# Unread matmuls in the front stages, a sequence half of 2304 rows, and weight casts issued at other steps

### Which function is being tuned?

```python
# x: [4, 4096, 1024]; the second stage reads it as it is, batch by batch here
x = x + outer_attention(layernorm(x))   # 16 heads; keys and values are 64 summaries, each a mean of 64 rows
h0 = layernorm(x)
x2 = h0
for l in range(2):                      # two layers, 8 heads of 64, window 512
    h = shift_token(x2)                 # upper 512 features come from the row before
    q, k, v = split(h @ wqkv[l])        # 1024 -> 3 * 512; q, k l2-normed, scaled, rotated
    x2 = x2 + local_attention(q, k, v) @ wo[l]       # each query sees itself and the 512 rows before
    h = layernorm(shift_token(x2))
    a, g = split(h @ w1[l] + b1[l])     # 1024 -> 2 * 2730
    x2 = x2 + (a * gelu(g)) @ w2[l] + b2[l]
x = x + x2
```

### What does the change do?

- Two of the four outer weights are cast at row steps 29 and 31 in place of 16 and 23, and one at 12 in place of 9.
- New steps `dm` put unread matmuls on TensorE: 32 of 128 columns at each of the row steps 26 to 30, 6 of 512 columns after each of the last group's five `kx`, 2 after each of its eight `kn`, and 1 or 2 in each slot of `b_part(-1)`.
- The eight casts of `w1` of layer 0: four in the outer stage (before: three), two between the projections (before: five), two among the first attention units. The first five loads of `w1` move from before the first units to slots 20 to 28.
- The first half of a sequence is 2304 rows (before: 2308). The layer-1 tile of 4 queries and its key group of 128 rows go, and so do 128 keys in each of the first layer-1 tiles. Rows that lie before the sequence are multiplied by zero in the layer-0 tile of 4 queries, by small VectorE instructions.

```diff
-HALF0 = 2308
+HALF0 = 2304
+NT0 = 19
-T0 = (-508, 1280)
+T0 = (-512, 1280)
...
-KVG += [KvGroup(1, 384, 128, 4, 0)]
...
-    TILES.append(AttTile(_l, 0, U0, 4, 384, 1, 0, 5, 0))
+    if _l == 0:
+        TILES.append(AttTile(_l, 0, U0, 4, 384, 1, 0, 5, 0))
...
-        _k = _q - 512 if _l == 0 else max(384, _q - 512)
+        _k = _q - 512 if _l == 0 else max(512, _q - 512)
...
         if i < NXT:
             o.put("x", i=i)
+        if 26 <= i < 31:
+            o.put("dm", i=i, h=8)
...
-        if i in (5, 12, 19):
-            o.put("w1c", l=0, i=i // 7)
+        if i in (4, 9, 14, 19):
+            o.put("w1c", l=0, i=i // 5)
...
-            if j % 2 == 1 and 4 * (g - 1) + j // 2 < 5:
-                q = 4 * (g - 1) + j // 2
-                out = out + [("w1c", dict(l=0, i=3 + q, v=QK0[g] + j + 1))]
+            if j == 5:
+                out = out + [("w1c", dict(l=0, i=3 + g, v=QK0[g] + j + 1))]
...
-    return out + kx[2] + kn[2]
+    busy = lambda h: [("dm", dict(i=-1, h=h))]
+    for q in range(5):
+        out = out + [kx[2][q]] + busy(6)
+    for q in range(8):
+        out = out + [kn[2][q]] + busy(2)
+    return out
...
+        if f < 0 and k in (3, 20):
+            out.append(("w1c", dict(l=0, i=6 + k // 20, j0=HEADS * units[k][0] + units[k][1])))
+        if f < 0 and k >= 20 and k % 2 == 0 and (k - 20) // 2 < RW1:
+            out.append(("w1l", dict(l=0, i=(k - 20) // 2)))
...
         ffn(half)
+        if f < 0:
+            out.append(("dm", dict(i=-1, h=2 if k < 4 or k >= len(units) else 1)))
...
     o.put("b2ld", l=0)
-    for n in range(RW1):
-        o.put("w1l", l=0, i=n)
...
-                    if i in (2, 9, 16, 23):
-                        w = (2, 9, 16, 23).index(i)
+                    if i in (2, 12, 29, 31):
+                        w = (2, 12, 29, 31).index(i)
                         gp.wait_ge(s_xn, i)
                         gp.dma_start(out=fw[w].rearrange("p (c f) -> p c f", c=8), in_=fw_d[w]).then_inc(s_fw[w], 16)
...
+                elif k == "dm":
+                    if i < 0 and n == 5:
+                        t.wait_ge(free_b[0], BY["ox2", NWT - 1].b0 + 1)
+                    for q in range(s.h if i < 0 else 4 * s.h):
+                        if i < 0:
+                            t.matmul(pg[:, 0:512], ident, maskt[:, 0:512], start=True, stop=True)
+                        else:
+                            t.matmul(pa[1][:, 0:128], ident, ident, start=True, stop=True)
```

More of the change, by code:

```diff
@@ L100 @@
 KVG += [KvGroup(0, 512 + GW * g, GW, GW, 4) for g in range(NG)]
-KVG += [KvGroup(1, 384, 128, 4, 0)]
 KVG += [KvGroup(1, 512 + GW * g, GW, GW, 4) for g in range(NG)]
-KV0 = [2, 9]
+KV0 = [2, 8]
 TILES = []
 for _l in range(2):
-    TILES.append(AttTile(_l, 0, U0, 4, 384, 1, 0, 5, 0))
+    if _l == 0:
+        TILES.append(AttTile(_l, 0, U0, 4, 384, 1, 0, 5, 0))
     for _i in range(18):
         _q = 512 + 128 * _i
-        _k = _q - 512 if _l == 0 else max(384, _q - 512)
+        _k = _q - 512 if _l == 0 else max(512, _q - 512)
         TILES.append(AttTile(_l, _i // 3, _q, 128, _k, (_q + 128 - _k) // 128, 4 + 128 * (_i % 3),
@@ L219, in kv_groups_of @@
 def kv_groups_of(f):
-    return [0, 1, 2] if f == 0 else [8, 9] if f == 6 else [f + 2] if f < 6 else [f + 3]
+    return [0, 1, 2] if f == 0 else [f + 2]
 def first_kv(i):
@@ L459, in v_last @@
     return [max(a for a in of if a % 2 == q) // 2 + 1 for q in range(2)]
-NU0 = HEADS * (NT // 2)
+NU0 = HEADS * NT0
 def pr_no(u):
@@ L572, in _prep_core @@
     zc = np.ones((128, 1), np.float32)
-    zc[U0 - 1 - 384, 0] = float(s)
+    zc[U0 - 1 - 384:, 0] = float(s)
     d = {
@@ L583, in _prep_core @@
         "zero": np.zeros((128, 512), np.float32),
-        "zerob": np.zeros((128, 8, 125), bfloat16),
+        "zerob": np.zeros((128, 8, 1), bfloat16),
         "wk": np.ascontiguousarray(np.asarray(inp["L0_attn_Wk"]).reshape(8, 128, DIM).transpose(1, 0, 2)),
@@ L634, in build_program @@
     zero_d = din("zero", [128, 512])
-    zerob_d = din("zerob", [128, 8, 125], BF16)
+    zerob_d = din("zerob", [128, 8, 1], BF16)
     fw_d = [din(nm, [128, 8, DIM]) for nm in ("wk", "wv", "wqT", "wout")]
@@ L646, in build_program @@
     b2_d = [din(f"b2_{l}", [1, DIM]) for l in range(2)]
-    out_d = nc.dram_tensor("out", [NOWN, DIM], F32, kind="ExternalOutput").ap()
+    out_d = nc.dram_tensor("out", [NOWN - 4, DIM], F32, kind="ExternalOutput").ap()
     def dsp(name, shape, dt=F32):
@@ L682, in build_program @@
         mus = sbt("mus", [128, 38], F32)
-        mus0 = sbt("mus0", [4, 2], F32)
+        zm = sbt("zmb", [4, 1], F32)
         wqkv = sbt("wqkvb", [128, 12288], BF16)
@@ L769, in build_program @@
         s_xfs = [sem(f"xf_out{i}") for i in range(NXR)]
-        s_sg, s_mu0 = sem("o_sigma"), sem("mini_sigma")
+        s_sg, s_ovz = sem("o_sigma"), sem("mini_edge")
         s_arow = sem("bias_row")
@@ L810, in turn_a @@
                 t.wait_ge(s_hTa, half_act[s.a - 2] + 1)
-        N_C0, N_C1 = 2, 17
+        N_C0, N_C1 = 2, 18
         def mask_of(tile, p, w):
@@ L829, in sync_program @@
                       (spread.rearrange("p (j r) -> p j r", j=8), spread_d), (swapm, swap_d), (maskt, masks_d),
-                      (minit, mini_d), (zc, zc_d), (qk[0], qk_d[0]), (qk[1], qk_d[1]), (lgb[0], lgb_d[0]),
+                      (minit, mini_d), (zc, zc_d), (zm, zc_d[124:128, :]), (qk[0], qk_d[0]), (qk[1], qk_d[1]), (lgb[0], lgb_d[0]),
                       (lgb[1], lgb_d[1]), (b1[0], b1_d[0]), (b1[1], b1_d[1]))
@@ L848, in sync_program @@
                         sy.dma_start(out=xT_d[0][:, :, 0:1].rearrange("c p u -> p c u"),
[L849 to L852, removed]
+                                     in_=zerob_d, allow_slow_non_contiguous=True).then_inc(s_zf, 16)
                 elif k == "ph":
@@ L871, in sync_program @@
                     X, S = TILES[i], BY["S", u].a
-                    w, r = 128 * X.nk, max(X.m, 16)
+                    w = 128 * X.nk
                     sy.wait_ge(free_a[S % 2], S // 2 + 1)
@@ L876, in sync_program @@
                         sy.wait_ge(full_v if which else s_av, no)
-                    sy.dma_start_transpose(out=pbuf[pT_no(u)][:, 0:w].rearrange("p (j q) -> p j q", q=128)[:, :, 0:r],
-                                           in_=pbuf[pr_no(u)][0:r, 0:w]).then_inc(s_pT[u % NB1], 16)
+                    sy.dma_start_transpose(out=pbuf[pT_no(u)][:, 0:w].rearrange("p (j q) -> p j q", q=128),
+                                           in_=pbuf[pr_no(u)][:, 0:w]).then_inc(s_pT[u % NB1], 16)
                 elif k == "b2ld":
@@ L896, in sync_program @@
                     if s.g == 0:
-                        sy.wait_ge(s_zf, 32)
+                        sy.wait_ge(s_zf, 16)
                         old = BY["os", NWT - 1].a
@@ L908, in sync_program @@
                         for q in range(2):
-                            last = [m for m in range(2 * 19) if m % 2 == q
+                            last = [m for m in range(2 * NT0) if m % 2 == q
                                     and TILES[W2N[m][1]].q0 < G.u0 + G.wd][-1]
@@ L925, in sync_program @@
                     if X.l == 1:
[L926 to L929, removed]
+                        for w in (W2OF[i - NT0 + 1, 0], W2OF[i - NT0 + 1, 1], W2OF[i - NT0, 1]):
                             sy.wait_ge(s_rst[w % 4], 16 * (w // 4 + 1))
@@ L941, in sync_program @@
                     if l == 1:
-                        w = W2OF[NT // 2 - 1, 1]
+                        w = W2OF[NT0 - 1, 1]
                         sy.wait_ge(s_rst[w % 4], 16 * (w // 4 + 1))
@@ L959, in sync_program @@
                     if hf == 1:
-                        if at % (NT // 2) == NT // 2 - 1:
+                        if at in (NT0 - 1, NT - 1):
                             sy.wait_ge(s_tail, 16 * (X.l + 1))
@@ L1021, in gpsimd_program @@
                     j0, j1 = 3 * i, min(3 * i + 3, NJ)
-                    if l == 0 and i >= 3:
+                    if l == 0 and i in (4, 5):
                         gp.wait_ge(s_kd, s.v)
-                    if l == 1:
+                    if l == 1 or i >= 6:
                         S = BY["S", s.j0].a
@@ L1043, in gpsimd_program @@
                                  in_=x2r[i % NXR][r:128, :]).then_inc(s_xfs[i % NXR], 16)
-                    if i == 3:
-                        gp.wait_ge(s_sg, 1)
-                        gp.dma_start(out=mus0, in_=mus[124:128, 0:2]).then_inc(s_mu0, 16)
                 elif k == "oy" and i % 2 == 1:
@@ L1069, in gpsimd_program @@
                         gp.wait_ge(s_sg, 19)
-                        gp.wait_ge(s_mu0, 16)
                     ad = gp.tensor_tensor(out=rs[i % 4][0:m, :], in0=rs[i % 4][0:m, :],
@@ L1077, in gpsimd_program @@
                         c = 2 * ((TILES[at].q0 - 384) // 128)
-                        ms2 = mus0 if m == 4 else mus[:, c:c + 2]
-                        gp.tensor_scalar(out=x2l[i % 2][0:m, :], in0=x2l[i % 2][0:m, :], scalar1=ms2[0:m, 1:2],
```

(32 more changed lines are left out.)

### What did one profiled run look like?

The page is one execution under the profiler, slowest core; times in us unless marked ns, Lnnn a source line. Parts: engine busy times, 40 slices in busy tenths (PEclk is TensorE's granted clock), DMA queues, the critical chain, the costliest instruction groups (busy, mean ns, idle before and its releaser), DMA issues.

```text
span 2396.2 us, 42553 instructions; the slowest of 8 cores (2360.9 to 2396.2 us)
## 1 busy us (share of the span) xinstructions
PE 2093.3 (87%) x13344; PEld 1059.4 (44%) x13344; DVE 1250.0 (52%) x2253; ACT 864.4 (36%) x1830; POOL 384.0 (16%) x444
## 2 busy tenths in 40 slices
PE   3359995668999989999899798899998999989987
PEld 1134442234545545545455443354453544535443
DVE  5559994544455455554555524554545545464531
ACT  3223453234254343543434322433423333242420
POOL 0022330000020120110201100203213031121203
PEclk7569997657999999999999877899999999999999
DMA  9956788983585795837448653478568484765753
GB/s 231 201 132 127 142 129 139 110 176 86 178 151 127 198 150 159 167 98 212 112 155 173 118 157 100 116 238 191 137 210 166 128 225 113 227 140 183 168 152 110
DMA packets 213806, 373.42 MB, mean 156 GB/s; under 512 B 111194, under 2 KB 131290, under 8 KB 211480
## 3 DMA queue, kind: packets, MB, share of 16 engines
q1 hardware_dynamic: 191736, 261.55, 40.5%
q0 software_dynamic: 21856, 109.16, 25.9%
HBM read 342.20 MB, written 86.86 MB: 179 GB/s over the span
## 4 chain that ended last, share of the span: by engine, by line
PE 67%; DVE 9%; DMA 9%; issue 5%; DVEq 4%; ACT 3%; SPq 2%; ACTq 0%; POOL 0%; POOLq 0%
PE pg L1345 29%; PE pg L1358 10%; PE pa L1218 5%; DMA wqkvb<-xs 4%; PE pa L1265 3%; PE pa L1313 3%; PE pa L1253 2%; DMA xTb<-xT_sp 2%; PE pa L1268 2%; DMA pr<-pr 2%; PE pa L1180 2%; DVE ng L1696 2%; DVEq L1542 2%; PE pt L1277 1%; PE pg L1197 1%
## 5 line engine op out<-in xcount | busy, mean ns | idle before, releaser
L1345 PE MATMUL pg<-hT,w1r 128*128 128x384 bf16 (+1 forms) x4224 | 722.0, 330 | 0.3
L1345 PEld LDWEIGHTS pg<-hT,w1r 128*128 128x128 bf16 x4224 | 411.9, 99 | 292.0 <-issue 23.0
L1358 PE MATMUL pg<-w2s,ms 128*128 128x512 bf16 (+1 forms) x1672 | 459.8, 387 | 5.7 <-DVE ms L1777 5.7
L1777 DVE SCALAR_TENSOR_TENSOR ms<-pg,b1b,gl 128x384 bf16<-128x384 f32 (+1 forms) x264 | 163.2, 618 | 434.7 <-PE pg L1345 434.6
L1478 ACT ACTIVATE pr<-pa,ng 128x640 bf16<-128x640 f32 (+4 forms) x304 | 229.5, 755 | 427.3 <-DVE ng L1696 399.2
L1696 DVE TENSOR_REDUCE ng<-pa 128x1 f32<-128x640 f32 (+4 forms) x304 | 233.5, 772 | 185.8 <-PE pa L1268 183.4
L1508 ACT ACTIVATE gl<-pg,b1b 128x384 bf16<-128x384 f32 (+1 forms) x264 | 153.6, 582 | 487.4 <-PE pg L1345 487.2
L1071 POOL TENSOR_TENSOR rs<-rs,b2b 128x512 f32<-128x512 f32 (+1 forms) x76 | 96.6, 1274 | 533.0 <-DMA rs<-mid_sp 527.3
L1358 PEld LDWEIGHTS pg<-w2s,ms 128*128 128x128 bf16 (+1 forms) x1672 | 133.0, 98 | 82.0 <-issue 14.4
L1265 PE MATMUL pa<-kring,qb 64*128 64x128 bf16 (+4 forms) x656 | 135.5, 295 | 24.0 <-ACT pr L1478 21.2
L1218 PE MATMUL pa<-xTb,wqkvb 128*128 128x384 bf16 (+2 forms) x864 | 151.8, 321 | 2.2 <-DVE xin L1735 1.8
(11 more groups left out here) (165 smaller groups left out, 2456.1 us busy)
## 6 DMA issues: line engine op xcount, KB each, us to landing
w1r<-w1b_sp SPq DMA_DIRECT2D x264, 512.0 KB, 4.0
w1b_sp<-w POOLq DMA_DIRECT2D x14, 1536.0 KB, 20.6
mid_sp<-xin POOLq DMA_DIRECT2D x72, 256.0 KB, 4.4
rs<-mid_sp SPq DMA_DIRECT2D x72, 256.0 KB
wqkvb<-xs SPq DMA_DIRECT2D x32, 512.0 KB, 17.2
x2r<-xs SPq DMA_DIRECT2D x22, 512.0 KB, 6.8
xf_sp<-x2r POOLq DMA_DIRECT2D x18, 512.0 KB, 11.7
xTb<-xT_sp SPq DMA_DIRECT2D x24, 384.0 KB, 6.7
```

The costliest lines, as they stand in the source:

```text
L1345: mm = t.matmul(pg[:, 512 * q:512 * q + w], w1r[n % RW1][:, 1024 * q + 128 * c:1024 * q + 128 * c + 128], hT[:, 388 * c + c0:388 * c + c0 ...
L1358: mm = t.matmul(pg[0:X.m, 512 * hf:512 * hf + 512], ms[:, 388 * j + q0:388 * j + q0 + X.m], w2s[:, DIM * j + 512 * hf:DIM * j + 512 * hf + ...
L1777: v.scalar_tensor_tensor(out=ms[:, c0:c0 + w], in0=pg[:, 512:512 + w], scalar=b1[l][:, NJ + i:NJ + i + 1], in1=gl[n % 2][:, 0:w], op0=OP.a ...
```

### How fast was the old version?

| | before |
|---|---|
| time, median of 3 | 2382.15 us (2379.23 to 2631.39) |
| the profiled execution's time | 2397.79 us |
| its span on the slowest core | 2396.2 us (all cores: 2360.9 to 2396.2) |
| mean granted TensorE clock of that core | 0.918 |
| PE busy | 2093.3 us (87%), 13344 matmuls |
| VectorE, ScalarE, GpSimd busy | 1250.0, 864.4, 384.0 us |
| DMA | 373.42 MB, mean 156 GB/s |
| chain that ended last | PE 67%, DVE 9%, DMA 9%, issue 5% |

### What was predicted before the run?

Bounds: outer-stage input rows sharing DMA with casts, low clock plus transfers and their issue from 360 to 570 us, and layer-1 matmuls. Terms 20 + 15 + 18 - 5 + 21 = 69 us gave 2313 us, range 2280 to 2348.

### Did it help?

New time over old: 0.9615, so faster.

The changed kernel took 2290.53 us (median of 4 runs), against 2382.15 us before; the ratio to the kernel before is 0.9615 (95% interval 0.9578 to 0.9652), some 92 us off. On a second chip the same ratio was 0.9607 (0.9587 to 0.9627). Both lie inside the range that was given, 2280 to 2348 us. All ratios leave out runs in which one die of the chip ran slower at a lower clock, such as one of 2491.09 us among these four.

A forecast was written before the change was run, and what follows sets the result against it.

The forecast's parts named there:

- The two late outer weight casts: Outer stage: two of four casts now follow the last rows and overlap the summary work; 20 us off.
- where 25 had been forecast: Outer stage: with the DMA engines 0.96 and 0.93 busy, the rows end some 25 us earlier.
- The stall of the first attention rows (xin) behind SyncE's queue: Before the first xin: one of five casts goes earlier, two later, and five loads later; 15 us off.
- The unread matmuls: Before the first attention units and in the outer stage: they lift the clock; 18 us off, less 5 us cost.
- a full clock saves 15 us there: Stretch from 510 to 570 us, PE busy 46.67 us of 60 at clock 0.57: full clock saves 15 us.
- where 3 had been forecast: Outer stage: the clock lifted by the unread matmuls saves 3 us.
- perhaps 5 us: Cost of the added unread matmuls, taken off the savings: perhaps 5 us.
- Layer 1's tile: Layer 1: the four-query tile goes, with its second-layer matmuls, projections, attention and Wo; 21 us off.
- 12 us for `w2`: Layer 1: 44 second-layer matmuls of the dropped four-query tile, at the mean 275 ns, are 12 us.
- The 9 us: Layer 1: the dropped tile's projections, attention and Wo, all on TensorE where it is busy, some 9 us.
- the rival for this stretch: Group 5's first w1 to group 6's: low clock, 0.8 to 0.9, makes most of the excess; no chance given.
- The warning case: Clock stays at half, unread matmuls lengthen both front stages by 15 us each, SyncE stalls 28 us: 2419 us; slower 0.03.

### Why was the prediction right, and where its steps were not?

The forecast was 2313 us, by 69 us of savings; the kernel took 2290.53 us, about 92 us less than before. The direction and the range held. Two of the terms were wrong by much, in opposite ways: one was some 13 us too large and one 37 us too small. That the time still fell inside the range is in that measure luck. The main cause of the measured outcome is the half of 2304 rows, which drops layer 1's tile of 4 queries with its key group of 128 rows: alone it gave a ratio of 0.9757, 58 us. The places of the casts and loads gave another 37 to 45 us, and the unread matmuls, which the title names first, nothing that could be measured (0.9607 with them, 0.9602 without, on one chip).

- **The two late outer weight casts, forecast at 20 us: right, a little small.** With them put back at the old row steps the kernel was 26 to 28 us slower (0.9725 against 0.9615 and 0.9607). The last row step fell from 134.4 to 109.7 us, by 24.7 us where 25 had been forecast, and unlike the forecast nearly all of it reached the first scores (168.2 to 143.4 us): the stretch between the two, in which the late casts land, stayed at 34 us.
- **The stall of the first attention rows (xin) behind SyncE's queue, forecast at 15 us: right in kind, 9 to 12 us.** Before, VectorE waited 10.8 to 16.9 us for that transfer, and TensorE 10.0 us behind it on the core that was read; in the changed kernel VectorE waited at most 5.6. With the casts and loads moved and no unread matmul added, the stretch from the first attention unit to the first `w1` took 104 us (median of the cores), in place of 112 before and 116 with the half of 2304 rows alone.
- **The unread matmuls, forecast at 18 us off less 5: wrong.** They did lift the clock, from 0.65 to 0.78 between the first unit and the first `w1`, not to full speed as "a full clock saves 15 us there" had it. The net gain there was 4 us; before the first scores it was 0 to 2 us where 3 had been forecast, and ahead of the first unit 3 us were lost. The term that the rows show to be mis-sized is the cost, "perhaps 5 us". In the two stretches from the first projection to the first `w1` the unread matmuls took 14.46 and 20.74 us of TensorE's time, and 7.3 and 9.1 us of that stood on the chain that ended last. Ahead of the first unit they stood between the dependent steps of the key scaling, each pair at 0.97 us, where the granted clock was about 0.5, the 1.2 GHz level. Behind it the kernel's own matmuls shrank from 83.62 to some 64 us of TensorE's time, and only 4 us of these 20 came back. How much of the rest the unread matmuls took up, and how much went into waits for VectorE, ScalarE and transfers, whose work was as long as before (VectorE busy 52.80 and 53.25 us, ScalarE 44.14 and 44.11), was not separated.
- **Layer 1's tile, forecast at 21 us: the term that was mis-sized, 58 us.** The forecast added up matmuls: 12 us for `w2` and 9 for projections, attention and Wo, "all on TensorE where it is busy". The `w2` matmuls give about half of their part: the stretch that holds them, from the first `w1` of layer 1's first group to that of its second, went from 151 to 144 us. The 9 us are the step that failed. On a core at full clock 39 us came from the one stretch before that, from the first `w1` of layer 0's last group to the first `w1` of layer 1, 185 us before and 146 with the half alone. TensorE's own busy time fell there by 27 us (161.50 to 134.51), 16 of it projections and 7 attention. The other 12 us are time in which it was idle, a term that the forecast did not have. Most of them lie in 14 us behind the last `w1`, in which VectorE worked through norm roots and scaling while PE was busy 4.30 us: projection steps of the next group are woven between `w1` matmuls, and a second key group gave more of them than there were places. The rest of the 58 us is spread over stretches that differ by a few microseconds, and was not placed.
- **Was it the clock?** That was the rival for this stretch, for six cores ran it at about 0.81. The two cores that did not still took 185 and 187 us, one of them at a granted 0.95 or more in 171 of its 185 us. Unread matmuls put into its thin places in the kernel before left the time at 1.0009, and the stretch at 184 to 192 us. So the steps are the cause; the 0.81 explains only the 17 us between the cores in that one trace.
- **The warning case (clock stays low, casts make another stall, 2419 us)** did not come. The clock did rise; neither the forecast nor this case allowed for a risen clock that brings nothing on balance.

### What carries over to other kernels?

Before adding unread matmuls, set their own time against what the clock can give: here they took 35 us of TensorE, 16 of them on the path, and the balance was nothing. Don't put them between two steps that depend on each other through a third engine. When a tile, a group or a head is dropped, price each kind of step that goes with it from its own rows: 9 us were put down without rows where TensorE's busy time fell by 27. Then look for steps that ran alone: a weave with a fixed number of places has an edge, and what lay beyond it here took 14 us with TensorE busy for 4. Casting loads that nobody needs yet belong behind the loads that everybody waits for, as 28 us here showed.

### What did the runs show of the hardware?

- Being busy did not bring the clock back at once. Three windows of the changed kernel on its slowest core (columns as in the tables above); in the last two the unread matmuls fill nearly every gap:

```profile
430.00:439.00 9.00, 6.30 (x30) 2.66 (x28) 7.08 (x16) 0.00 (x0) 0.00 (x0) 1.00 1.03 117
439.00:450.00 11.00, 10.64 (x25) 1.92 (x25) 4.61 (x9) 0.00 (x0) 0.00 (x0) 0.51 0.79 144
450.00:473.00 23.00, 22.20 (x98) 8.06 (x98) 8.33 (x23) 9.21 (x31) 0.52 (x1) 0.50 0.74 144
```

  TensorE was busy 32.84 of 34 us, and the granted clock was 0.51 and 0.50, the 1.2 GHz level; before the clock fell the engine had been busy 6.30 of 9 us, nearly all with unread matmuls. The kernel before, which has none, shows the same at the same place, with TensorE busy for only 22.25 of 34 us (core 5):

```profile
451.00:485.00 34.00, 22.25 (x103) 8.31 (x104) 17.55 (x40) 9.60 (x32) 0.00 (x0) 0.50 0.93 148
```

  So the unread matmuls did not shorten this stretch of half clock. Why the clock was withheld there was not tried.
- A third value stood in the records beside half and full clock: 0.81. In the trace of before it was held for some 160 us, with dips to half clock, on cores 0 to 3, 6 and 7 and not on 4 and 5, which made a stretch of 185 to 187 us last 201 to 208. Cores 6 and 7 had it once more, between dips, from about 412 to 571 us. In the trace with the outer casts put back, groups of `w1` and `w2` that take 151 us elsewhere took 174 or 175 us at 0.81. The Trainium skill, "TensorE: Matmul & The Clock Gate", Part 1, describes a peak-current limiter that takes a whole die to 13/16 of the clock, 0.8125, once three of its cores run dense matmuls. The value agrees with these traces; the reach does not, since cores 6 and 7 had it without 4 and 5, and here the measurement decides: it came by pairs of cores.
